# Moving the split of the row maxima from VectorE to GpSimd, one transpose for four, whole products, and a row mask added on VectorE

**Profiler page.** The page is one execution under the profiler, slowest core; times in us unless marked ns, Lnnn a source line. Parts: engine busy times, 40 slices in busy tenths (PEclk is TensorE's granted clock), DMA queues, the critical chain, the costliest instruction groups (busy, mean ns, idle before and its releaser), DMA issues.

```text
span 795.5 us, 13359 instructions
## 1 busy us (share of the span) xinstructions
PE 709.3 (89%) x4680; PEld 334.2 (42%) x4680; DVE 576.7 (72%) x1352; ACT 491.5 (62%) x994; POOL 258.0 (32%) x470
## 2 busy tenths in 40 slices
PE   5489998998989989989989999999998999999943
PEld 3245554554543332344335344344433533533422
DVE  3377677776879889887986986887887798697111
ACT  3136666666565766776776676667677667667711
POOL 4212234233150160052352332415415233134263
PEclk9669999998999999999999999999999999999977
DMA  3752432716316425523414414324152332140000
GB/s 87 193 155 62 151 98 61 238 39 213 85 46 185 108 68 153 151 64 117 122 42 150 122 46 147 95 71 148 33 164 63 117 84 59 31 124 2 31 20 13
DMA packets 80042, 78.77 MB, mean 99 GB/s; under 512 B 4260, under 2 KB 76644, under 8 KB 79976
## 3 DMA queue, kind: packets, MB, share of 16 engines
q1 hardware_dynamic: 79976, 77.93, 34.0%
HBM read 44.81 MB, written 32.52 MB: 97 GB/s over the span
## 4 chain that ended last, share of the span: by engine, by line
PE 71%; DVE 19%; POOL 3%; DMA 2%; ACT 2%; issue 2%; SPq 1%; POOLq 0%; DVEq 0%; ACTq 0%
PE pv_ps L905 18%; PE shared L859 17%; PE st_ps L879 16%; DVE row_max L1091 8%; PE shared L947 6%; PE shared L959 4%; PE shared L952 3%; PE shared L916 2%; DVE stats L1038 2%; PE shared L941 2%; PE shared L862 1%; DVE max_parts L1102 1%; PE st_ps L882 1%; DVE max_parts L1104 1%; DMA k_scratch<-k_parts 1%
## 5 line engine op out<-in xcount | busy, mean ns | idle before, releaser
L1091 DVE TENSOR_REDUCE row_max<-shared 128x1 f32<-128x512 f32 (+3 forms) x768 | 435.3, 616 | 111.9 <-PE shared L859 57.5
L736 ACT ACTIVATE probs<-st_ps 128x512 f32<-128x512 f32 (+3 forms) x768 | 376.2, 542 | 164.5 <-PE st_ps L879 103.3
L859 PE MATMUL shared<-kstk,qstk 72*128 72x512 bf16 (+3 forms) x768 | 255.9, 366 | 17.8 <-DVE row_max L1091 13.4
L879 PE MATMUL st_ps<-qstk,kstk 75*128 75x512 bf16 (+3 forms) x768 | 259.3, 361 | 8.3 <-ACT probs L736 8.3
L905 PE MATMUL pv_ps<-probs,vpad 128*32 128x512 f32 (+3 forms) x1536 | 187.4, 560 | 0.7 <-ACT probs L736 0.7
L859 PEld LDWEIGHTS shared<-kstk,qstk 72*128 72x128 bf16 x768 | 76.9, 100 | 189.9 <-DVE row_max L1091 95.0
L879 PEld LDWEIGHTS st_ps<-qstk,kstk 75*128 75x128 bf16 x768 | 75.0, 100 | 70.3 <-ACT probs L736 13.4
L638 POOL COPY vpad<-v_sb 128x128 f32<-128x128 f32 x48 | 13.8, 290 | 160.5 <-PE pv_ps L905 160.5
L905 PEld LDWEIGHTS pv_ps<-probs,vpad 128*32 128x32 f32 x1536 | 30.4, 108 | 66.1 <-ACT probs L736 32.7
L862 PE MATMUL shared<-mask_q,id_b 128*128 128x128 bf16 x256 | 57.4, 234 | 0.0
L655 POOL TENSOR_TENSOR q_r<-q_f,q_parts 128x512 f32<-128x512 f32 x11 | 12.8, 1159 | 134.6 <-ACT q_parts L779 134.6
(11 more groups left out here) (142 smaller groups left out, 686.4 us busy)
## 6 DMA issues: line engine op xcount, KB each, us to landing
qstk<-q_scratch SPq DMA_DIRECT2D x48, 288.0 KB
kstk<-k_scratch SPq DMA_DIRECT2D x48, 288.0 KB
q_scratch<-q_parts SPq DMA_DIRECT2D x33, 384.0 KB, 3.9
k_scratch<-k_parts SPq DMA_DIRECT2D x33, 384.0 KB, 4.4
w_post<-in_w_exp SPq DMA_DIRECT2D x8, 579.5 KB, 4.9
rows_post<-in_rows_exp SPq DMA_DIRECT2D x8, 384.0 KB, 4.7
w_in<-in_w_exp SPq DMA_DIRECT2D x8, 193.0 KB, 2.6
q_scratch<-q_parts SPq DMA_DIRECT2D x6, 192.0 KB, 4.3
```

Of the source, the lines that this page charges most:

```text
L736: nc.scalar.activation(probs[:, tick % PBUF, slot, lo:S], st_ps[:, (NJ * tick + slot) % RING, lo:S], ACT.Exp, scale=SCALE).then_inc(exp_do ...
L859: ins = nc.tensor.matmul(dst[:, 0:keys], qstk[0:KROWS, h, t * P:(t + 1) * P], kstk[0:KROWS, h, 0:keys], start=True, stop=(knd == "B"))
L879: ins = nc.tensor.matmul(st_ps[:, i % RING, lo:S], kstk[0:KALL, h, key * P:(key + 1) * P], qstk[0:KALL, h, lo:S], start=True, stop=(b.step ...
L1091: v.tensor_reduce(row_max[:, g % 2, t, c:c + 1], shared[:, use.bank(("S", n)), 0:keys], AX.X, ALU.max)\
```

**Old kernel.**

- time, median of 3 runs: 794.21 us
- profiled execution: 797.59 us, span 795.5 us
- TensorE matmul busy: 709.3 us (89%)
- VectorE busy: 576.7 us (72%)
- ScalarE busy: 491.5 us (62%)
- GpSimd busy: 258.0 us (32%)
- the four VectorE operations of the split (L1099, L1100, L1102, L1104), 48 of each: 17.2 + 11.4 + 17.0 + 16.0 us
- the chain that ended last: TensorE 71%, VectorE 19%; of that row maxima (L1091) 8%, `max_parts` L1102 1%, L1104 1%; transposes of the parts (L916) 2%
- TensorE loads of S tiles (L859) that waited for the row maxima: 95.0 us in 133 waits
- window 150 to 250 us (kind A): matmul busy 91.73, VectorE 75.92 of 100 us
- window 400 to 600 us (kind B): matmul busy 191.12, VectorE 159.83 of 200 us

**Task.**

```python
h = _layernorm(x) * (1 + ca) + sa                        # x: (4, 512, 128)
x = x + ga * attention(h)                                # 16 heads of 8, causal, then Wmix
h = _layernorm(x) * (1 + cb) + sb
# mixture of 4 experts, 2 chosen for each of the 4 sequences by a gate on the mean of h
x = x + gb * sum(weight[e] * encoder_layer(h, e) for e in top2(gate(h)))
# encoder_layer: 16 heads of 8 without a mask, out projection, layernorm, relu feed forward of 512, layernorm

def attention(x):
    q, k, v = heads(x @ Wq + bq), heads(x @ Wk + bk), heads(x @ Wv + bv)
    scores = einsum('bhqd,bhkd->bhqk', q, k) / 8 ** 0.5
    scores = where(tril, scores, -inf)
    return merge(softmax(scores) @ v) @ Wmix + bmix
```

**Patch.** The four operations of `split_max` go from VectorE to GpSimd, and VectorE writes the maxima negated. The parts are stored as (part, head, tile), so one transpose of 48 columns turns them instead of four of 12, and the copy and the DMA take 48 rows of 128. The `off` items stand one or more slots later. GpSimd's items `nm2`, `nm3` and `nm4` are divided into shorter ones. The projections to q and k and the first feed forward product write 512 columns at once instead of twice 256. The mask matmul of the S tiles of kind A is gone: VectorE adds the mask and takes the maximum in one instruction.

```diff
-    (0, 0, "stk3"), (0, 3, "off1"), (1, 0, "vp3"), (3, 3, "mx2"), (4, 3, "off2"), (7, 3, "mx3"), (8, 3, "off3"),
+    (0, 0, "stk3"), (1, 0, "off1"), (1, 0, "vp3"), (3, 3, "mx2"), (5, 0, "off2"), (7, 3, "mx3"), (9, 1, "off3"),
...
-    (12, 1, "stk2"), (12, 3, "off0"), (13, 0, "vp2"), (15, 3, "mx1"),
+    (12, 1, "stk2"), (13, 0, "off0"), (13, 0, "vp2"), (15, 3, "mx1"),
...
# GpSimd
+            def split_max(unit, g, n):
+                q = g % 2
+                pool.wait_ge(max_done, n)
+                chain = Chain(pool, parts_chain, 3, unit * NQ + g)
+                first, rest = max_parts[:, q, 0, :, :], max_r[:, q, :, :]
+                chain.link(nc.gpsimd.tensor_copy(first, neg_max[:, q, :, :]))
+                chain.link(pool_tt(rest, neg_max[:, q, :, :], first, ALU.subtract))
+                chain.link(nc.gpsimd.tensor_copy(max_parts[:, q, 1, :, :], rest))
+                chain.end()
+                pool_tt(max_parts[:, q, 2, :, :], rest, max_parts[:, q, 1, :, :], ALU.subtract).then_inc(parts_ready, 1)
...
-                elif name == "nm4":
+                elif name == "g4":
...
+                elif name == "nm4":
+                    normalise(3, u - 1 - NA, y_n, t2)
+                elif name == "fin":
...
# ScalarE
-                nc.scalar.activation(off_rows[:, g % 2, :], bank(b, name).bitcast(BF16)[0:PARTS * NJ, 0:S], ACT.Copy)\
+                nc.scalar.activation(off_rows[:, g % 2, :], bank(b, name).bitcast(BF16)[0:PARTS * NJ * T, 0:P], ACT.Copy)\
...
# TensorE, score_tile
-                ins = nc.tensor.matmul(dst[:, 0:keys], qstk[0:KROWS, h, t * P:(t + 1) * P], kstk[0:KROWS, h, 0:keys],
-                                       start=True, stop=(knd == "B"))
-                if knd == "A":
-                    ins = nc.tensor.matmul(dst[:, t * P:keys], id_b[:, :], mask_q[:, :], start=False, stop=True)
-                ins.then_inc(s_full, 1)
+                nc.tensor.matmul(dst[:, 0:keys], qstk[0:KROWS, h, t * P:(t + 1) * P], kstk[0:KROWS, h, 0:keys],
+                                 start=True, stop=True).then_inc(s_full, 1)
# TensorE, turn_off
-                dst = bank(b, name).bitcast(BF16)
-                for t in range(T):
-                    ins = nc.tensor.transpose(dst[0:PARTS * NJ, t * P:(t + 1) * P],
-                                              max_parts[:, g % 2, t, :, :].rearrange("p i j -> p (i j)"), id_b[:, :])
-                ins.then_inc(misc_full, 1)
+                nc.tensor.transpose(bank(b, name).bitcast(BF16)[0:PARTS * NJ * T, 0:P],
+                                    max_parts[:, g % 2, :, :, :].rearrange("p i j t -> p (i j t)"), id_b[:, :])\
+                  .then_inc(misc_full, 1)
# TensorE, q, k and ff
+            def to_features(b, name, w, src):
+                wait_for_bank((b.u, name))
+                nc.tensor.matmul(bank(b, name), w, src, start=True, stop=True).then_inc(misc_full, 1)
...
# VectorE
-                v.tensor_reduce(row_max[:, g % 2, t, c:c + 1], shared[:, use.bank(("S", n)), 0:keys], AX.X, ALU.max)\
-                 .then_inc(max_done, 1)
+                scores, found = shared[:, use.bank(("S", n)), 0:keys], neg_max[:, g % 2, c, t:t + 1]
+                if knd == "A":
+                    if n == 0:
+                        dve.wait_ge(consts_made, 1)
+                    wait(dve, max_done, n - (BANKS - 1))
+                    ins = v.tensor_tensor_reduce(masked[:, n % BANKS, 0:keys], scores, mask_q[:, S - keys:S], -1.0, -MASKED,
+                                                 ALU.add, ALU.min, found)
+                else:
+                    ins = v.tensor_reduce(found, scores, AX.X, ALU.max, negate=True)
+                ins.then_inc(max_done, 1)
```

More of the change, by code:

```diff
@@ L80 @@
     "A": [
-        (0, 1, "loadA"), (2, 2, "ln1a"), (3, 1, "nm1"), (8, 0, "hT-"), (8, 0, "hT"), (9, 1, "q-"), (9, 1, "q"),
-        (10, 2, "k-"), (10, 2, "k"), (11, 2, "q2"), (12, 2, "scrq"), (12, 2, "k2"), (13, 2, "scrk"),
+        (0, 1, "loadA"), (2, 2, "ln1a"), (3, 1, "nm1"), (8, 0, "hT-"), (8, 0, "hT"), (9, 1, "q"),
+        (10, 2, "k"), (11, 2, "q2"), (12, 2, "scrq"), (12, 2, "k2"), (13, 2, "scrk"),
     ],
     "B": [
-        (2, 0, "loadB"), (6, 0, "q-"), (6, 0, "q"), (7, 0, "k-"), (7, 0, "k"), (8, 2, "q2"), (9, 2, "k2"),
+        (2, 0, "loadB"), (6, 0, "q"), (7, 0, "k"), (8, 2, "q2"), (9, 2, "k2"),
         (10, 0, "scrq"), (11, 0, "scrk"),
@@ L92 @@
         (3, 2, "aT-"), (3, 2, "aT"), (5, 1, "opA-"), (5, 1, "opA"), (5, 1, "st2"),
-        (6, 1, "nm2"), (11, 0, "h2T-"), (11, 0, "h2T"), (12, 0, "gsum"), (13, 0, "gate"),
+        (6, 1, "nm2"), (8, 1, "h2"), (11, 0, "h2T-"), (11, 0, "h2T"), (12, 0, "gsum"), (13, 0, "gate"),
     ],
@@ L97 @@
         (2, 3, "preB"), (3, 2, "aT-"), (3, 2, "aT"), (5, 1, "opB-"), (5, 1, "opB"), (5, 1, "st3"),
[2 rows of a table removed]
+        (6, 1, "nm3"), (8, 1, "x1"), (9, 3, "g4"), (8, 0, "x1T-"), (8, 0, "x1T"), (9, 0, "ff0"), (9, 2, "ff1"),
+        (10, 0, "ff2"), (10, 2, "ff3"),
         (11, 2, "out0"), (12, 0, "out1"), (12, 2, "out2"), (13, 0, "out3"), (13, 0, "st4"),
[1 row of a table removed]
+        (13, 2, "nm4"), (15, 3, "fin"), (15, 3, "store"),
     ],
@@ L106 @@
 TENSOR_ORDER = (("T0",), ("T1", "S0", "S1", "T2", "P"), ("S2",), ("T3", "S3"))
-ONE_PIECE = ("gate", "off0", "off1", "off2", "off3", "out0", "out1", "out2", "out3")
+ONE_PIECE = ("off0", "off1", "off2", "off3", "q", "k", "ff0", "ff1", "ff2", "ff3", "out0", "out1", "out2", "out3", "gate")
 PV_SLOT = 1
@@ L227, in adaln_kernel @@
         k_parts = sb("k_parts", [P, PARTS, S], BF16)
[L228 to L231, removed]
+        neg_max = sb("neg_max", [P, 2, NJ, T])
+        max_r = sb("max_r", [P, 2, NJ, T])
+        max_parts = sb("max_parts", [P, 2, PARTS, NJ, T], BF16)
+        off_rows = sb("off_rows", [PARTS * NJ * T, 2, P], BF16)
         w_a = sb("w_a", [P, 4 * D])
@@ L304, in adaln_kernel @@
         id_b = sb("id_b", [P, P], BF16)
-        mask_q = sb("mask_q", [P, P], BF16)
+        mask_q = sb("mask_q", [P, S])
+        masked = sb("masked", [P, BANKS, S], BF16)
         mask_k = sb("mask_k", [P, P], BF16)
@@ L393, in adaln_kernel @@
         y_chain = sem("y_chain")
+        acc_chain = sem("acc_chain")
         gate_chain = sem("gate_chain")
@@ L599, in _ @@
                                                base=0, pattern=[[-1, P]], channel_multiplier=1))
-            chain.link(nc.gpsimd.tensor_copy(mask_q[:, :], neg[:, :]))
+            nc.gpsimd.memset(mask_q[:, 0:S - P], 0.0)
+            chain.link(nc.gpsimd.tensor_copy(mask_q[:, S - P:S], neg[:, :]))
             chain.link(nc.gpsimd.affine_select(out=mask_k[:, :], in_=zeros[:, :], compare_op=ALU.is_ge, fill=MASKED,
@@ L644, in item @@
                 u = b.u
-                if name == "nm1":
+                if name[0:2] == "mx":
+                    g = int(name[2])
+                    unit = u + 1 if g < 2 else u
+                    split_max(unit, g, (unit * NQ + g + 1) * NJ * T)
+                elif name == "nm1":
                     normalise(0, u + 2, x_n, x_in)
@@ L666, in item @@
                 elif name == "nm2":
+                    wait(pool, a_out, (u - 1) * LOADS["a_out"] * DMA)
+                    normalise(1, u - 1, h2_n, x2)
+                elif name == "h2":
                     n = u - 1
-                    wait(pool, a_out, n * LOADS["a_out"] * DMA)
                     c = Chain(pool, h2_chain, 2, n)
-                    normalise(1, n, h2_n, x2)
                     c.link(pool_tt(row_w[:, :], mod_post[:, 2, :], ones_row[:, :], ALU.add))
@@ L681, in item @@
                 elif name == "nm3":
+                    normalise(2, u - 1 - NA, x1_n, t2)
+                elif name == "x1":
                     n = u - 1 - NA
-                    normalise(2, n, x1_n, t2)
                     pool_tt(row_t[:, :], rows_post[:, 2, :], rows_post[:, 3, :], ALU.add)
@@ L690, in item @@
                     pool_tt(x1[:, :, :], x1[:, :, :], over_tiles(row_t[:, :]), ALU.add).then_inc(x1_ready, 1)
-                elif name == "nm4":
+                elif name == "g4":
                     n = u - 1 - NA
-                    c = Chain(pool, y_chain, 4, n)
+                    c = Chain(pool, y_chain, 3, n)
                     c.link(pool_tt(row_g[:, :], gb_post[:, :], wsel[:, n:n + 1].to_broadcast([P, D]), ALU.mult))
@@ L699, in item @@
                     c.link(pool_tt(out_pre[:, :, :], before_it[:, :, :], over_tiles(row_t[:, :]), ALU.add))
-                    normalise(3, n, y_n, t2)
+                    c.end()
+                elif name == "nm4":
+                    normalise(3, u - 1 - NA, y_n, t2)
+                elif name == "fin":
+                    n = u - 1 - NA
+                    c = Chain(pool, acc_chain, 1, n)
                     wait(pool, norm_ready[3], n + 1)
@@ L913, in turn_off, with in_bank @@
                 wait_for_bank((b.u, name))
-                dst = bank(b, name).bitcast(BF16)
-                for t in range(T):
```

(35 more changed lines are left out.)

**Predicted.** TensorE was taken to bound the kernel (busy 191 of 200 us in the experts, 92 of 100 in the causal stage). Gains of 15 + 10 + 8 = 33 us, less some 4, gave 29 us and 765 us, range 745 to 783.

**Effect.** Change in run time: -3.2%.

The changed kernel took 772.75 us (median of 4 executions, 766.67 to 778.82), the kernel before 794.67 us beside it. The ratio is 0.9675, 95% interval 0.9628 to 0.9723; the slowest of the four executions is left out of it. That is 22 us faster, where 29 us were forecast; 765 us was predicted and 745 to 783 us was the range.

What follows compares the result with a forecast made beforehand.

Steps and rivals of the forecast that it cites:

- The split moved off VectorE: Row maxima's four split operations, holding VectorE 61.6 us on the chain: moving them to GpSimd was counted at 15 us.
- The later slots of the turns: Turns of the maxima: later slots leave GpSimd about a microsecond or more for the split; no gain of their own counted.
- Fewer transposes: Turns on TensorE: 192 transposes cost 19.7 us; with a quarter left some 13 us go, 10 us counted.
- The mask matmuls: Causal stage on TensorE: dropping 256 mask matmuls of 0.06 us frees 15 us; 8 counted, as the stage isn't full.
- VectorE pays nothing: Masked row maximum on VectorE: no extra cost if the new instruction costs 424 ns for 256 columns, against 418 for a reduction.
- The products of 512 columns: TensorE products: no gain at full clock, since passes of 256 columns at 0.215 us each already hide the weight loads.
- Small packets and GpSimd holding VectorE up: DMA of the parts and VectorE: a deduction of some 4 us from the summed gain.
- The rival, a new instruction 0.35 us dearer: Causal stage on VectorE: 256 dearer mask-and-maximum instructions add 90 us, kernel near 809 us; chance of slower 0.06.

**Why the forecast of faster was right and its largest step wrong.**

The main cause of the measured gain, as the kernels run, is the order of the work, not where it is done. Putting the turns of the maxima one or more slots later and dividing GpSimd's long items, with everything else as before, took the kernel from a mean of 796.7 us to 778.3 us: 18.4 of the 21.0 us by which the changed kernel (775.7 us) beats it. By the slope of 0.37 us for a microsecond at the half clock, 4.2 of these are the later turns, 6.8 the divided items, and the other 7 are the clock, which stood at 1.2 GHz for 60 us instead of 80.

At an equal 80 us of half clock the shares are others: the gain is 22.3 us, of which the order brings 11.0, the mask matmuls and the turns 14.6, and the move of the split takes 3.3 away. Mask and turns are then the larger part, but most of it doesn't arrive. 14.6 less 3.3 is 11.3, and the changed kernel is only 2.6 us faster than the one with the new order alone, because its half clock is 84 us and not 60, which costs 0.37 us for each.

- **The split moved off VectorE was to give 15 us, the largest term.** Wrong. With the split back on VectorE the changed kernel took 771.6 us at 80 us of half clock, against 774.4; in the kernel with old transposes and masks the move cost 3.3 us. The rows behind the term were right: 1.02, 1.14 and 1.08 us for 16 columns, on the chain, with TensorE waiting. The inference that only a move would free this time was wrong. Each slow operation ended just after a GpSimd operation of 1.15 to 1.30 us did, so the price was that of a collision. Dividing GpSimd's items, with the split left on VectorE, took it from 3.53 to 2.38 us (0.80 without collisions) and a unit of the experts from 63.2 to 62.0. The collisions that remained hardly stood in anybody's way: moving the split as well shortens such a unit by 0.4 to 0.5 us.

  The move adds more than that, since the split now holds up GpSimd's last item, that the DMA queue, and TensorE waits about 2 us for the parts of the maxima in three units. Nor did VectorE's load set TensorE's waits: with VectorE 54 us less busy, the loads of S tiles waited 119.4 us for row maxima, 95.0 before. The Trainium skill states the collision ("SBUF — State Buffer", section "SBUF: two separate sides"): a port pair that VectorE shares with GpSimd is an exclusive lock, taken by a VectorE operation in a two-port mode or with two inputs in SBUF, and the loser blocks for the whole instruction. The trace agrees as far as it shows: each of the three ended 0.03 to 0.04 us after GpSimd's.
- **The later slots of the turns were mentioned only as room for GpSimd.** They were a term of their own: alone they took the kernel before to 785.4 us, 11 us less. The overlooked part is the clock. TensorE, with no matmul from 545.0 to 546.2 us in the kernel before, ran the next 3.4 us at 0.51 of its clock, and so in four units of the experts; with the later slots the clock was 1.00 through all of them.
- **Fewer transposes were to give 10 us.** Right in kind, mis-sized: 5.1 us at an equal clock. The busy time went from 19.7 to 11.6 us, 8.1 less, where the forecast had some 13 (three quarters of 19.7 are 14.8). Four transposes overlap and took 0.41 us of busy time together, one takes 0.24 alone, so three quarters fewer are not three quarters less time.
- **The mask matmuls were to give 8 us.** Right at an equal clock: 9.5 us when they were put back. The step "VectorE pays nothing" held in time though not in kind: there is a second instruction of 83 ns, 21.3 us in all, and with the row mask left out altogether the kernel took 774.6 us against 774.4.
- **The products of 512 columns were to bring nothing.** Right as far as known: 1.02 us against 1.03 for one product in the traces, and the measured parts leave 0.0 us for them. No run has them alone; the parts are good to about 2 us together, so that they close to 0.1 us is luck.
- **Small packets and GpSimd holding VectorE up were to cost 4 us.** The cost of about 3 us that came with the move has another cause, the order in GpSimd and in the DMA queue. What the small packets cost was not isolated.
- **What the forecast did not have** is that the half clock moves with the change. The five kernels without the mask matmuls of the S tiles had means of 84 to 108 us of it, the five with them 60 to 80, so fewer matmuls in the causal stage are likely behind the growth; the one kernel that differs from the changed one in this alone (72 us against 84) lies within the spread of single executions. The stretches of 13.7 us are in the causal stage. One lay right behind 3.5 us in which TensorE was busy for 2.12 and waited 1.38 us, because VectorE chose the experts and was late with a row maximum. In another execution of the same kernel the same stop left the clock at 1.00. Why it falls in one and not in the other no run settled. So the kernel has no single time: 766.7 to 786.9 us in eight executions.
- **The rival, a new instruction 0.35 us dearer,** did not occur: 420 ns for 256 columns and 83 behind it.

That the forecast of 29 us came so near to the 22 is luck: two terms that it lacked (later slots and divided items, 11.0 us and the clock with them) stood in for one that was not there.

**What to carry to other kernels.**

When a tiny operation is slow on the chain, look at what the other engines do in the same microsecond before moving it: a reordering of the neighbour may be worth more than the move, and an item moved to an in-order queue delays all that stands behind it there, DMA issues too. Put an item that needs a chain of small operations a tick behind them, since TensorE can pay for the stop twice, once in the wait and once in the clock afterwards. Where single executions differ by 1 or 2%, compare kernels at an equal share of half clock as well as by their times.

**What the runs showed of the hardware.**

- The clock fell behind stops of TensorE of 1.2 to 2.0 us, for 3.4 us in the experts and for 13.7 us in the causal stage of the changed kernel. It did not fall behind each: a stop of 1.37 us left it at 1.00 in all units of the experts (kernel before with later slots), and the same stop of 1.38 us was followed by the half clock in one execution of the changed kernel and not in another.
- A microsecond more at the half clock went with 0.37 us more of time, over 65 executions.
- VectorE operations of 16 columns took 1.0 to 1.2 us instead of 0.17 while GpSimd ran tensor operations on SBUF. The new instruction, with one operand in PSUM and one in SBUF, was not held up (of all 256 the longest took 0.69 us, for 512 columns).
